# Two attention layers on one core: the next tile's scores ahead of the first half of a maximum

## The chip, the cores and the metric

The kernel runs on one core of one Trainium2 chip. The core has engines that work side by side, each through its own list of instructions in order: TensorE (PE, matmuls; its weight loads are shown as PEld), VectorE (DVE), ScalarE (ACT), GpSimd (POOL) and SyncE (SP), which issues the DMAs. They wait for each other by semaphores. The metric is the device time of one execution in microseconds, the median of several.

## The reference

Input x is 8 images of 512 channels by 32 x 32 = 1024 positions. The first layer is group norm, attention in 8 heads of 64 channels, a projection and the residual:

```python
xn = group_norm(x, norm_w, norm_b)
qkv = jnp.einsum('bchw,oc->bohw', xn, qkv_w)
q, k, v = jnp.split(qkv.reshape(Bx * NUM_HEADS, 3 * head_dim, N), 3, axis=1)
attn = jax.nn.softmax(jnp.einsum('bct,bcs->bts', q * scale, k * scale), axis=-1)
h = jnp.einsum('bts,bcs->bct', attn, v)
h = jnp.einsum('bchw,oc->bohw', h.reshape(Bx, Cx, Hx, Wx), proj_w) + proj_b[None, :, None, None]
return h + x
```

The second layer is attention over all positions in one head, whose queries and keys are the same 64 channels, and whose output is scaled by gamma and added to x:

```python
energy = jnp.einsum('bnd,bdm->bnm', q, k)
out = jnp.einsum('bcj,bij->bci', v, jax.nn.softmax(energy, axis=-1))
out = gamma[0] * out.reshape(b, c, h, w) + x
```

All of it is in 32-bit floats. The change is in the first layer's heads.

## The kernel before

The images are worked on one after the other: a prologue (v, q and k of the first two heads), the 8 heads, the projection, layer 1. To keep the accuracy of 32 bits, each operand is split into a high part that TensorE takes whole and a low part, the remainder; a product is then made of two or three matmuls of 128 x 512.

A head has 8 tiles (`ST`), and an image 64, numbered i = h * 8 + j. In a tile of head h:

- **Scores, S** (`head_scores`): four matmuls (L1440 and L1441 twice) into one of the two bank pairs s0 and s1, by the tile's parity. The second of each pair also subtracts the maximum of each query, which has therefore to be known before.
- **Exponentials**: ScalarE makes E's high part (L844, `eh`), and then the exponential in place in the score's own bank (L847). VectorE subtracts the one from the other to get the low part (L1159, `el`), in two halves, L0 and L1; the second one frees the bank (`drained`). So scores of tile i + 1 wait until the low part of tile i - 1 is finished.
- **E times V**: two matmuls with the high part (L1500, P0 and P1; in the last head L1517 and L1518), and two with the low part of the tile before (L1540).
- **The maximum**: exact maxima of the scores of a tile that comes seven tiles later (`MAX_AHEAD`): `max_part` multiplies 128 queries by the keys of one half of the positions (M0, `only=0`, and M1, `only=1`, both L1434), and VectorE reduces each half to a column (R0 and R1, L1104). Both halves go to the same bank, m1, one after the other. The last seven tiles of an image have no maximum to make.
- **A unit of other work** (`unit_of`): three matmuls of a later head's q and k (L1382 to L1384 with `w_qk`), in the last heads of the projection. When a q/k half is complete, ScalarE and VectorE split it (L838, L1093); a complete piece of the projection is added by VectorE (L1170). At a head's start and middle two matmuls more add the sums of E (L1549, L1551).

The order on each engine is written out by hand: the loops over h and j at the end of TensorE's `image` for TensorE, the loop over h and j in VectorE's `image` for VectorE, which per tile reads R0, L0, (a split or an addition), R1, L1. The programs are not looped on the chip; each engine goes through its list once. The functions that the change touches and those that it calls:

Of the kernel before, what the change touches and what calls it, by code (L numbers as in the profile page):

```python
# [10 lines left out]
ST = N // P  # L11

QT = ST // 2
HEADS = 8
# [82 lines left out]
def max_of(h, j):  # L97

    i = h * ST + j + MAX_AHEAD
    return divmod(i, ST) if i < HEADS * ST else None  # L100
# [76 lines left out]
def summed_tiles(h, n):  # L177

    return QT - n if h < LAST else 0
# [37 lines left out]
def attention_kernel(nc, x, wqk, wv, wv1, wp, wq1, pb, norm_w, norm_b, bv1, bq1, gamma, group, out):  # L217
    with ExitStack() as ctx:
# [96 lines left out]
        def half(n):  # L315
            return slice(n * HALF, (n + 1) * HALF)
# [1041 lines left out]
        def _(pe):  # L1358
# [11 lines left out]
            def wait_free(im, what, pair=None):  # L1370
                pe.wait_ge(drained[pair or pair_of(what)], use(im, what, pair))
# [4 lines left out]
            def fill(ins, what, pair=None):  # L1376
                ins.then_inc(filled[pair or pair_of(what)], 1)
# [37 lines left out]
            def max_part(im, h, t, only=None):  # L1415
                s = slot_of(h)
                uses = max_uses(h, t)
                for n in range(NH):
                    if only not in (None, n):
                        continue  # L1420
                    if h < HEADS:
                        if n == 0 and t % QT == 0:
                            pe.wait_ge(q_twin, 16 * (im * HEADS * NH + h * NH + t // QT + 1))
                        if t == 0:
                            pe.wait_ge(k_high_in, 16 * (im * HEADS * NH + h * NH + n + 1))
                            pe.wait_ge(k_low_in, 16 * (im * HEADS * NH + h * NH + n + 1))
                    elif t == 0:
                        wait_drained(im, ("g", n))
                    pair, what = uses[min(n, len(uses) - 1)]
                    if n == 0 or len(uses) > 1:  # L1430
                        wait_free(im, what)
                    ps = bank["acc"][:, half(n)] if pair == "acc" else misc(pair)
                    queries = slice(t // QT * HALF + t % QT, (t // QT + 1) * HALF, QT)
                    last = nc.tensor.matmul(ps, q_hh[s][:, queries], k_hl[s][:, half(n)], start=True, stop=True)  # L1434
                    if n == NH - 1 or len(uses) > 1:
                        fill(last, what)

            def scores(h, ps, keys, n):
                s = slot_of(h)
                nc.tensor.matmul(ps, k_hl[s][:, keys], q_hh[s][:, half(n)], start=True, stop=False)  # L1440
                return nc.tensor.matmul(  # L1441
                    ps, k_h1[h % 2][0 : D + 1, keys], q_lm[s][0 : D + 1, half(n)], start=False, stop=True
                )

            def key_tiles(j):

                n, pair = divmod(j, ST // NH)
                return ((2 * pair, n), (2 * pair + 1, n))

            def head_scores(im, h, j):  # L1450
                what = ("s", h, j)
                wait_free(im, what)
                if j % QT == 0:
                    pe.wait_ge(row_back[j // QT], 16 * (im * (HEADS + 1) + h + 1))
                if j == 0:
                    pe.wait_ge(qk_twin[h % 2], 16 * (im * (HEADS // 2) + h // 2 + 1))
                for a, (key, n) in enumerate(key_tiles(j)):
                    last = scores(h, bank[S[j % 2]][:, half(a)], slice(key * P, (key + 1) * P), n)
                fill(last, what)
# [20 lines left out]
            def image(b, last_image):  # L1480
                a_bank, b_bank = (bank["acc"][:, half(i)] for i in range(2))

                def head_sums(h, j):

                    i = h * ST + j
                    pe.wait_ge(e_hi, b * TILES + i + 1)
                    for a in range(2):
                        nc.tensor.matmul(b_bank[0 : D + 2, :], ones_after, eh[i % 2][:, half(a)], start=False, stop=False)

                def head_pv_hi(h, j, a):  # L1490
                    i = h * ST + j
                    n, t = divmod(j, QT)
                    if a == 0:
                        if i == 0:
                            wait_free(b, ("pv",))
                        if t == 0:
                            pe.wait_ge(a_taken, b * UNITS + NH * h + n)
                        pe.wait_ge(e_hi, b * TILES + i + 1)
                    key = key_tiles(j)[a][0]
                    last = nc.tensor.matmul(  # L1500
                        a_bank, head_high_v(h, key), eh[i % 2][:, half(a)], start=t == 0 and a == 0, stop=t == QT - 1 and a == 1
                    )
                    if a:
                        last.then_inc(hi_done, 1)

                def last_pv_hi(j, a):

                    i = LAST * ST + j
                    if (j, a) == (0, 0):
                        pe.wait_ge(a_taken, (b + 1) * UNITS)  # L1510
                    if (j, a) == (QT, 0):
                        pe.wait_ge(b_taken, (b + 1) * UNITS)
                    if a == 0:
                        pe.wait_ge(e_hi, b * TILES + i + 1)
                    key, n = key_tiles(j)[a]
                    ps, moving = bank["acc"][:, half(n)], eh[i % 2][:, half(a)]
                    nc.tensor.matmul(ps, head_low_v(LAST, key), moving, start=key == 0, stop=False)  # L1517
                    last = nc.tensor.matmul(ps[0:D, :], last_v_low(key), moving, start=False, stop=False)  # L1518
                    if a:
                        last.then_inc(hi_done, 1)  # L1520

                def last_pv_lo(j):
                    i = LAST * ST + j
                    wait_drained(b, ("s", LAST, j))
                    for a, (key, n) in enumerate(key_tiles(j)):
                        last = nc.tensor.matmul(
                            bank["acc"][:, half(n)], head_low_v(LAST, key), el[i % 2][:, half(a)],
                            start=False, stop=key == ST - 1,
                        )
                    last.then_inc(pv_done, 1)  # L1530
# [66 lines left out]
                def unit(work):  # L1597
                    if work and work[0] == "qk":
                        qk_part(b, *work[1:])
                    if work and work[0] == "proj":  # L1600
                        project_first(*work[1:])

                for h in range(HEADS):
                    for j in range(ST):
                        i = h * ST + j
                        maximum = max_of(h, j)
                        if maximum:
                            max_part(b, *maximum, only=0)
                        if i + 1 < HEADS * ST:
                            head_scores(b, *divmod(i + 1, ST))  # L1610
                        if h == LAST and j == QT:
                            last_pv_lo(j - 1)
                        if h == LAST:
                            last_pv_hi(j, 0)
                        else:
                            if j % QT >= summed_tiles(h, j // QT):
                                head_sums(h, j)
                            head_pv_hi(h, j, 0)
                        if maximum:
                            max_part(b, *maximum, only=1)  # L1620
                        if h == LAST:
                            last_pv_hi(j, 1)
                        else:
                            head_pv_hi(h, j, 1)
                        if h == LAST and j not in (0, QT):
                            last_pv_lo(j - 1)
                        elif i and j == 0 or h < LAST and j:
                            head_pv_lo(*divmod(i - 1, ST))
                        unit(unit_of(i))
                        if i and j == 0 or h < LAST and j == QT:  # L1630
                            head_summed(*divmod(i // QT - 1, NH))
                        if h == LAST and j in (QT + 1, QT + 2):
                            project_last(j - QT - 1, 0, 2)
# [79 lines left out]
                for n in range(NH):  # L1713
                    for j in range(ST):
                        i = n * ST + j
# [18 lines left out]
            for b in range(B):  # L1734
                image(b, b == B - 1)
                if b + 1 < B:
                    prologue(b + 1, PROLOGUE)
# [43 lines left out]
```

## Time and profile before

| | |
|---|---|
| median of 3 runs | 2805.45 us (2802.34 to 2807.01) |
| time of the profiled execution | 2808.24 us |
| its span, first to last instruction | 2806.2 us |
| TensorE busy, share of the span | 2744.7 us, 98% |
| VectorE | 2172.9 us, 77% |
| ScalarE | 1705.3 us, 61% |
| GpSimd | 1447.9 us, 52% |
| mean granted clock of TensorE | 0.997 |

The first two rows are times of whole executions; what lies between the profiled execution's time and its span, some 2 us, is ahead of the first instruction and behind the last. The busy shares are means over stages that differ. A matmul's row is longer than the time until the next one may start, so a busy TensorE can hide short pauses; times from start to start tell more.

### The profile page before, as it was taken

The page shows a single profiled execution, that of the slowest core. Times are in us where ns is not written, and L with a number is a line of the kernel's source. Part 1 is how long each engine was busy: PE and PEld are TensorE (multiplying, and loading weights), DVE is VectorE, ACT ScalarE, POOL GpSimd, SP SyncE. Part 2 cuts the span into 40 slices and gives each one's busy share as a digit, 9 for nine tenths or more (in the row PEclk, how much of TensorE's full clock was granted, in tenths as well). Part 3 has the DMA queues.
Part 4 walks back from the last instruction along what each step waited for, and adds up shares of the span by engine and source line. Part 5 has one row for each costly group of instructions (what it writes and reads, how often), then busy time and mean ns, then how long its engine had stood idle before and what let it go on. Part 6 is the DMA issues. An engine that isn't in the chain of part 4 may idle for free.

```text
span 2806.2 us, 35869 instructions
## 1 busy us (share of the span) xinstructions
PE 2744.7 (98%) x11600; PEld 2159.0 (77%) x11600; DVE 2172.9 (77%) x3454; ACT 1705.3 (61%) x2251; POOL 1447.9 (52%) x1143
## 2 busy tenths in 40 slices
PE   5999999999999999999999999999999999999997
PEld 4777887778877788777887778877788777877786
DVE  4788768887688877888768887688876887768875
ACT  3677437774377743776437864478644775458753
POOL 2687027870188602885038940388313882148811
PEclk9999999999999999999999999999999999999999
DMA  8353323533235322353124441254313443135420
GB/s 308 94 129 94 115 76 78 130 93 105 76 87 138 102 79 76 99 137 102 68 83 118 113 130 38 84 127 126 114 36 96 123 123 103 46 89 136 106 61 31
DMA packets 171354, 285.55 MB, mean 102 GB/s; under 512 B 71584, under 2 KB 71712, under 8 KB 167712
## 3 DMA queue, kind: packets, MB, share of 16 engines
q1 hardware_dynamic: 171168, 283.25, 36.7%
q8 instruction: 94, 1.54, 0.2%
q14 instruction: 92, 0.75, 0.1%
HBM read 135.08 MB, written 28.02 MB: 58 GB/s over the span
## 4 chain that ended last, share of the span: by engine, by line
PE 94%; DMA 2%; DVE 1%; ACT 1%; POOL 1%; issue 1%; SPq 1%; POOLq 0%; DVEq 0%; ACTq 0%
PE ps_s L1440 11%; PE ps_s L1441 9%; PE ps_misc L1434 8%; PE ps_acc L1540 7%; PE ps_acc L1500 7%; PE ps_misc L1382 6%; PE ps_misc L1384 6%; PE ps_misc L1383 6%; PE ps_s L1383 4%; PE ps_s L1382 4%; PE ps_s L1384 4%; PE ps_acc L1701 2%; PE ps_misc L1701 2%; PE ps_acc L1692 2%; PE ps_acc L1691 2%; PE ps_misc L1691 2%
## 5 line engine op out<-in xcount | busy, mean ns | idle before, releaser
L844 ACT ACTIVATE eh<-ps_s 128x1024 fp32r<-128x1024 f32 (+1 forms) x640 | 602.2, 941 | 473.3 <-PE ps_s L1441 466.0
L1104 DVE TENSOR_REDUCE mx_half<-ps_misc 128x1 f32<-128x512 f32 x992 | 681.0, 690 | 242.1 <-PE ps_misc L1434 212.2
L1159 DVE TENSOR_TENSOR el<-ps_s,eh 128x512 fp32r<-128x512 f32 x1024 | 694.3, 681 | 38.7 <-ACT ps_s L847 37.9
L847 ACT ACTIVATE ps_s<-ps_s 128x1024 f32<-128x1024 f32 (+1 forms) x640 | 599.2, 936 | 0.0
L721 POOL TENSOR_TENSOR e_add<-e_add,eh 128x512 f32<-128x512 f32 x336 | 433.5, 1290 | 84.9 <-ACT eh L844 67.1
L1440 PE MATMUL ps_s<-q_hh,k_hl 128*128 128x512 f32 x896 | 369.7, 413 | 10.7 <-DMA q_lm<-mx 7.6
L1441 PE MATMUL ps_s<-q_lm,k_h 65*128 65x512 f32 x896 | 356.5, 398 | 0.0
L1500 PE MATMUL ps_acc<-eh,v_all 128*128 128x512 f32 x896 | 355.0, 396 | 0.0
L721 POOL TENSOR_TENSOR hf<-hf,eh 128x512 f32<-128x512 f32 x224 | 289.1, 1291 | 17.6
L1434 PE MATMUL ps_misc<-k_hl,q_hh 128*128 128x512 f32 x736 | 289.5, 402 | 1.2 <-DVE mx_half L1104 1.2
L1540 PE MATMUL ps_acc<-el,v_all 128*66 128x512 f32 x896 | 279.6, 393 | 0.0
L1434 PEld LDWEIGHTS ps_misc<-k_hl,q_hh 128*128 128x128 f32 x736 | 224.6, 309 | 42.1 <-issue 4.3
L833 ACT ACTIVATE v_all<-ps_s 128x512 fp32r<-128x512 f32 x128 | 76.5, 598 | 295.8 <-PE ps_s L1384 295.8
L1382 PE MATMUL ps_misc<-xh,w_qk 128*128 128x512 f32 x576 | 233.3, 405 | 11.1 <-DVE xl L1069 9.4
L1383 PE MATMUL ps_misc<-xl,w_qk 128*128 128x512 f32 x576 | 227.6, 395 | 0.0
L1384 PE MATMUL ps_misc<-xh,w_qk 128*128 128x512 f32 x576 | 227.5, 395 | 0.0
L1440 PEld LDWEIGHTS ps_s<-q_hh,k_hl 128*128 128x128 f32 x896 | 169.4, 189 | 74.7 <-DVE el L1159 18.7
L691 POOL TENSOR_TENSOR gm<-gm 128x4 f32<-128x4 f32 x8 | 8.1, 1019 | 423.8 <-DVE gm L1057 423.8
L803 POOL TENSOR_TENSOR x_mid<-hl_f,x_mid 128x512 f32<-128x512 f32 x32 | 54.2, 1707 | 303.0 <-DVE hl_f L1282 303.0
L718 POOL TENSOR_TENSOR e_add<-eh 128x512 f32<-128x512 f32 x56 | 72.4, 1292 | 261.3 <-ACT eh L844 258.2
L1383 PE MATMUL ps_s<-w_v,xh 128*128 128x512 f32 x512 | 200.4, 391 | 0.0
L1382 PE MATMUL ps_s<-w_v,xh 128*128 128x512 f32 x512 | 200.3, 391 | 0.0
(175 smaller groups left out, 5643.0 us busy)
## 6 DMA issues: line engine op xcount, KB each, us to landing
w_qk<-qk_hl SPq DMA_DIRECT2D x70, 512.0 KB, 4.5
w_v<-v_hl SPq DMA_DIRECT2D x22, 1024.0 KB, 5.6
x_in<-in_x SPq DMA_DIRECT2D x8, 2048.0 KB, 8.5
x_mid<-in_x SPq DMA_DIRECT2D x32, 512.0 KB, 4.0
out<-x_mid SPq DMA_DIRECT2D x16, 1024.0 KB, 4.4
ha_other<-ha SPq DMA_DIRECT2D x112, 128.0 KB, 3.3
ha<-rden_row SPq DMA_DIRECT2D x112, 128.0 KB, 3.2
k_hl<-q_hh SPq DMA_DIRECT2D x96, 128.0 KB, 2.3
```

Of the source, the lines that this page charges most:

```text
L721: added(nc.gpsimd.tensor_tensor(total, total, e[:, half(a)].bitcast(F32), ALU.add))
L844: nc.scalar.activation(eh[i % 2][:, 0:width], src, ACT.Exp, scale=scale).then_inc(e_hi, 1)
L847: nc.scalar.activation(src, src, ACT.Exp, scale=scale).then_inc(e_full, 1)
L1104: drain(nc.vector.reduce_max(mx_half[h % 2][:, t, n : n + 1], misc(pair), AX_X), what)
L1159: low = nc.vector.tensor_tensor(el[i % 2][:, c], bank[S[j % 2]][:, c], eh[i % 2][:, c].bitcast(F32), ALU.subtract)
L1382: nc.tensor.matmul(ps, w_high, m_high, start=start, stop=False)
L1383: nc.tensor.matmul(ps, w_high, m_low, start=False, stop=False)
L1384: return nc.tensor.matmul(ps, w_low, m_high, start=False, stop=stop)
L1434: last = nc.tensor.matmul(ps, q_hh[s][:, queries], k_hl[s][:, half(n)], start=True, stop=True)
L1440: nc.tensor.matmul(ps, k_hl[s][:, keys], q_hh[s][:, half(n)], start=True, stop=False)
L1441: return nc.tensor.matmul(ps, k_h1[h % 2][0 : D + 1, keys], q_lm[s][0 : D + 1, half(n)], start=False, stop=True)
L1500: last = nc.tensor.matmul(a_bank, head_high_v(h, key), eh[i % 2][:, half(a)], start=t == 0 and a == 0, stop=t == QT - 1 and a == 1)
```

## The change

In each tile of the heads, TensorE now multiplies the four scores of the next tile first and the first half of the maximum after them. All semaphores, counts and banks are as they were, and so are the lists of the other four engines.

```diff
                     for j in range(ST):
                         i = h * ST + j
                         maximum = max_of(h, j)
+                        if i + 1 < HEADS * ST:
+                            head_scores(b, *divmod(i + 1, ST))
                         if maximum:
                             max_part(b, *maximum, only=0)
-                        if i + 1 < HEADS * ST:
-                            head_scores(b, *divmod(i + 1, ST))
                         if h == LAST and j == QT:
                             last_pv_lo(j - 1)
```

TensorE's list in one tile in the middle of a head, before (`ps_misc` is the bank m1 in rows of L1434, m0 in those of L1382 to L1384; in brackets stand the semaphores that an instruction waits for, `m1_drained` being what the reduction of the half before raises, `s1_drained` what the low part L1 raises):

```order
L1434 MATMUL ps_misc<-k_hl,q_hh 128x512 [waits m1_drained]
L1440 MATMUL ps_s<-q_hh,k_hl 128x512 [waits s1_drained]
L1441 MATMUL ps_s<-q_lm,k_h 128x512
L1440 MATMUL ps_s<-q_hh,k_hl 128x512
L1441 MATMUL ps_s<-q_lm,k_h 128x512
L1500 MATMUL ps_acc<-eh,v_all 128x512 [waits e_hi,a_taken]
L1434 MATMUL ps_misc<-k_hl,q_hh 128x512 [waits m1_drained]
L1500 MATMUL ps_acc<-eh,v_all 128x512
L1540 MATMUL ps_acc<-el,v_all 66x512 [waits s1_drained]
L1540 MATMUL ps_acc<-el,v_all 66x512
L1382 MATMUL ps_misc<-xh,w_qk 128x512
```

The same tile in TensorE's list after the change:

```order
L1440 MATMUL ps_s<-q_hh,k_hl 128x512 [waits s1_drained]
L1441 MATMUL ps_s<-q_lm,k_h 128x512
L1440 MATMUL ps_s<-q_hh,k_hl 128x512
L1441 MATMUL ps_s<-q_lm,k_h 128x512
L1434 MATMUL ps_misc<-k_hl,q_hh 128x512 [waits m1_drained]
L1500 MATMUL ps_acc<-eh,v_all 128x512 [waits e_hi,a_taken]
L1434 MATMUL ps_misc<-k_hl,q_hh 128x512 [waits m1_drained]
L1500 MATMUL ps_acc<-eh,v_all 128x512
L1540 MATMUL ps_acc<-el,v_all 66x512 [waits s1_drained]
L1540 MATMUL ps_acc<-el,v_all 66x512
L1382 MATMUL ps_misc<-xh,w_qk 128x512
```

Between the two halves of a maximum stood five matmuls and stands one; ahead of the first half now stand the scores with their wait. VectorE's list, here from the low half of one tile to that of the next but one, is the same before and after:

```order
L1104 TENSOR_REDUCE mx_half<-ps_misc 128x1 [waits m1_filled]
L1159 TENSOR_TENSOR el<-ps_s,eh 128x512 [waits pv_done,e_full]
L1104 TENSOR_REDUCE mx_half<-ps_misc 128x1 [waits m1_filled]
L1159 TENSOR_TENSOR el<-ps_s,eh 128x512
L1104 TENSOR_REDUCE mx_half<-ps_misc 128x1 [waits m1_filled]
L1159 TENSOR_TENSOR el<-ps_s,eh 128x512 [waits pv_done,e_full]
L1093 TENSOR_TENSOR q_lm<-ps_misc,q_hh 128x512 [waits qk_hi]
L1104 TENSOR_REDUCE mx_half<-ps_misc 128x1 [waits m1_filled]
L1159 TENSOR_TENSOR el<-ps_s,eh 128x512
```

Nothing moved there; the reductions alternate with the low halves, and the second tile shown has the split of a q/k half in its middle.

## Rows read from the trace of the kernel before

**Rows 1.** Waits of PE, whole run: who waited <- for whom: us, times, longest.

```profile
PE ps_s L1440 <- DMA q_lm<-mx: 7.6, 4, 4.7
...
PE ps_misc L1434 <- DVE mx_half L1104: 1.2, 7, 0.2
```

**Rows 2.** Waits of PE's weight loads, whole run.

```profile
PEld ps_s L1440 <- DVE el L1159: 23.3, 82, 0.5
```

**Rows 3.** Window of image 4's tiles with a maximum: length, then busy us, clock, DMA.

```profile
1113.50:1297.80 184.30, 184.13 (x768) 141.07 (x767) 155.24 (x261) 144.44 (x178) 156.26 (x121) 1.00 0.43 106
```

**Rows 4.** Timeline of PE (start, length): M0 of image 4's tiles 0, 48, 56.

```profile
1113.55 0.40 PE L1434 MATMUL ps_misc<-k_hl,q_hh 128*128 128x512 f32 x1
...
1270.57 0.40 PE L1434 MATMUL ps_misc<-k_hl,q_hh 128*128 128x512 f32 x1
...
1297.78 0.39 PE L1434 MATMUL ps_misc<-k_hl,q_hh 128*128 128x512 f32 x1
```

**Rows 5.** Timeline of all engines, an ordinary tile of image 4.

```profile
1158.53 0.39 PE L1383 MATMUL ps_misc<-xl,w_qk 128*128 128x512 f32 x1
...
1158.76 0.40 PE L1384 MATMUL ps_misc<-xh,w_qk 128*128 128x512 f32 x1
...
1158.99 0.40 PE L1434 MATMUL ps_misc<-w_v 128*128 128x512 f32 x1
...
1159.43 0.69 DVE L1104 TENSOR_REDUCE mx_half<-ps_misc 128x1 f32<-128x512 f32 x1 [0.33 <-PE ps_misc L1434]
...
1160.04 0.68 DVE L1159 TENSOR_TENSOR el<-ps_s,eh 128x512 fp32r<-128x512 f32 x1
...
1160.45 0.40 PE L1434 MATMUL ps_misc<-w_v 128*128 128x512 f32 x1
```

**Rows 6.** Timeline of all engines, a tile with a split, and the next one's start.

```profile
1176.27 0.68 DVE L1159 TENSOR_TENSOR el<-ps_s,eh 128x512 fp32r<-128x512 f32 x1
...
1176.87 0.68 DVE L1093 TENSOR_TENSOR q_lm<-ps_misc,q_hh 128x512 fp32r<-128x512 f32 x1
...
1177.47 0.68 DVE L1104 TENSOR_REDUCE mx_half<-ps_misc 128x1 f32<-128x512 f32 x1
...
1178.07 0.68 DVE L1159 TENSOR_TENSOR el<-ps_s,eh 128x512 fp32r<-128x512 f32 x1
...
1178.80 0.19 PEld L1440 LDWEIGHTS ps_s<-w_v 128*128 128x128 f32 x1 [0.29 <-DVE el L1159]
...
1179.84 0.40 PE L1500 MATMUL ps_acc<-eh,v_all 128*128 128x512 f32 x1
```

**Rows 7.** Timeline of all engines, image 2, where a maximum's load waits for a reduction.

```profile
428.31 0.68 DVE L1104 TENSOR_REDUCE mx_half<-ps_misc 128x1 f32<-128x512 f32 x1
...
429.11 0.31 PEld L1434 LDWEIGHTS ps_misc<-k_hl,q_hh 128*128 128x128 f32 x1 [0.56 <-issue]
...
429.77 0.69 DVE L1104 TENSOR_REDUCE mx_half<-ps_misc 128x1 f32<-128x512 f32 x1 [0.17 <-PE ps_misc L1434]
```

**Rows 8.** Groups of VectorE in the window of rows 3: busy us, mean ns | idle before.

```profile
L1159 DVE TENSOR_TENSOR el<-ps_s,eh 128x512 fp32r<-128x512 f32 x112 | 76.3, 681 | 0.3 <-ACT ps_s L847 0.3
L1093 DVE TENSOR_TENSOR q_lm<-ps_misc,q_hh 128x512 fp32r<-128x512 f32 x8 | 5.5, 681 | 0.0
L1170 DVE SCALAR_TENSOR_TENSOR x_mid<-ps_misc,cols,x_mid 128x512 f32<-128x512 f32 x4 | 3.0, 742 | 0.0
```

**Rows 9.** Windows near the program's start, columns as in rows 3.

```profile
72.00:74.00 2.00, 1.96 (x9) 1.43 (x7) 1.20 (x2) 0.47 (x1) 0.00 (x0) 1.00 0.94 196
74.00:78.00 4.00, 0.00 (x0) 0.00 (x0) 1.82 (x2) 0.13 (x1) 0.00 (x0) 0.98 1.04 256
78.00:84.00 6.00, 5.31 (x13) 4.19 (x14) 1.29 (x2) 1.94 (x2) 1.27 (x1) 0.50 0.10 39
```

## The prediction

> **What bounds the kernel now.** I read three views: the waits of TensorE, to see whether any engine holds it up; then the busy time of the stretch that the edit touches; then the timeline of single tiles there, instruction by instruction, because the edit changes an order and nothing else.
>
> TensorE is the bound. Apart from the program's start, before any head, its matmuls wait only some microseconds for anyone: 1.2 us at the maximum's matmul for VectorE's reduction, 7.6 us at a score for a DMA [rows 1], and its weight loads 23.3 us at a score for the last low half [rows 2]. In the fourth image's head tiles TensorE is busy 184.13 us of 184.30, VectorE 155.24, GpSimd 156.26, ScalarE 144.44 [rows 3]. The reader is to see two things: nothing waits, but VectorE has only 16% left, so an order in which VectorE and TensorE wait for each other in turn would show at once.
>
> The pace: the first half of maximum 0 starts at 1113.55, that of tile 48 at 1270.57, that of tile 56 (the last of an image) at 1297.78 [rows 4]: 56 tiles in 184.23 us, 3.29 us each. An image has 57 tiles with a maximum, the eight images 456.
>
> **What the change does to a tile.** I call the halves of the maximum M0 and M1, their reductions R0 and R1, the four score matmuls S, the halves of E's product with V P0 and P1, the two subtractions that give the low half L0 and L1. M0 and M1 write the same bank m1. So M1 waits until R0 has read it, and M0 until the previous R1 has. In the order of before, four scores and P0 stand between M0 and M1; afterwards P0 alone. VectorE's order stays R0, L0, R1, L1. S waits for the previous tile's L1, as its bank is L1's source.
>
> *The cover that goes.* In an ordinary tile of before, M0 starts at 1158.99, R0 at 1159.43 (0.44 later), and R0 takes 0.69; M1 starts at 1160.45 [rows 5]. R0 is done at 1160.12, 0.33 before M1 is due: S and P0 hide it. Behind P0 alone M1 would be due two matmuls, some 0.47 us, after M0, and R0 ends 1.13 after M0. M1 is therefore late in all 456 tiles, and behind it in TensorE's queue stand P1, two low-half products, three projection matmuls and the next S.
>
> *What is late next.* If only that were lost, TensorE would make it up against VectorE's idle time. It can't, because S now stands ahead of M0. R0 can't start until S and M0 have run, S can't start until the previous L1 has ended, and L1 stands behind R0, L0 and R1 on VectorE. Before, R0 was fed while S still waited; now one tile's whole VectorE work and TensorE's S and M0 stand in one ring. I add up the ring from one L1's end to the next:
>
> - L1's end to S's weight load 0.05: L1 starts at 1178.07 and takes 0.68, the load starts at 1178.80. From there to the fifth matmul 1.04 (1178.80 to 1179.84), with the 0.11 that a first load in the open costs [rows 6]. M0 takes that fifth place: 1.09.
> - M0 to R0 0.44, R0 itself 0.69 [rows 5]: 2.22.
> - R0's end to R1. The nearest row is the same matmul waiting for the same reduction in the second image: the reduction ends at 428.99, the next one starts at 429.77, 0.78 later. But its load starts 0.12 after the end where S's load needs 0.05, and that M0 waits for three semaphores more. I take 0.05 and the 0.66 from load to reduction (429.11 to 429.77) [rows 7]: 0.71. The low bound takes S's open load in its place: 0.05 + 0.11 + 0.44 = 0.60. The sum is 2.93. L0 runs in this time (0.61 after R0's start, and 0.60 long) and costs nothing in an ordinary tile.
> - R1 to L1 0.61, as R0 to L0 (1159.43 to 1160.04) [rows 5], L1 0.68: 4.22 us for a tile.
>
> Two kinds of tile are longer. Where VectorE also splits a q/k half or adds a projection, R0, L0, that work and R1 follow each other at 0.60 (1176.27, 1176.87, 1177.47) [rows 6], so R1 starts 0.61 + 0.60 + 0.60 = 1.81 after R0 and not 1.40: 0.41 more, in two tiles of each of the first six heads (the row shown has 8 of an image's 12) and, with an operation 0.06 longer (742 ns against 681), 0.47 in four tiles of the seventh [rows 8]. Where TensorE adds the two matmuls of the sums at a head's start and middle, the eight matmuls from P1 to S take 1.86 at 0.23 each (1158.53 to 1158.76) [rows 5] behind some 0.45 for M1's open load, 2.3 in all; VectorE's branch from that load, 0.66 + 0.61 + 0.68 + 0.05 + 0.11, is 2.1. That is 0.2 more, twice a head.
>
> *The sum.* A head becomes 8 x 4.22 + 2 x 0.41 + 2 x 0.2 = 35.0 us, the seventh 33.8 + 4 x 0.47 + 0.4 = 36.0; 56 tiles 246.0 against 184.2, so 61.8 more. The 57th tile has only the local wait, 1.13 + 0.05 + 0.22 for the open load - 0.47 = 0.93. That is 62.7 an image, 502 for eight. Some 3 us of the score's DMA waits [rows 1] vanish in slower tiles. 499 us, with 2808.24 the time of the profiled execution, makes 3307; the median of the three runs shown is 2.8 lower, so 3304.
>
> ScalarE and GpSimd don't become late: their 144 and 156 us [rows 3] get 246 us to run in. The exponentials gain from the earlier scores nothing that anybody waits for.
>
> A rule of the Trainium skill would make it cheaper: the page "TensorE: Matmul & The Clock Gate", section "Step-by-step: what each phase is for", says that TensorE pulls weight loads ahead of matmuls in flight. If M1's and S's loads were already done when the wait ends, the ring would lose 0.11 at S and about 0.19 at M1 (then L0 on VectorE decides), some 115 us in all, and the time would be 3190. The trace disagrees for a load whose matmul waits: S's starts 0.05 behind the end of L1 [rows 6].
>
> **The rivals.**
> - *Only the local wait.* M1 is late by 0.93 in each tile, but L1 ends before TensorE comes to S, so no ring closes: 456 x 0.93 = 424, 3229. For it: between M1 and S stand six matmuls. Against it: they need 0.45 + 1.39 = 1.84 from M1's load, and L1's way to S 2.11. It decides at 2.11 < 1.84. Loads done ahead would end near here too. Together 0.06.
> - *Faster.* R0 could be done when TensorE comes to M1, so that the earlier S is all that happens; then at most the 23.3 us of waits at the score's load [rows 2] go: 2782. It needs M0's start to the bank's release under 0.47; the rows make it 1.18. 0.02.
> - *The clock falls.* In these heads it is granted in full, 1.00 [rows 3], 2.4 GHz. At the start TensorE ran until 74 us, was idle for 4 us, and then had 0.50, 1.2 GHz: 13 matmuls in 5.31 busy us, 0.41 each [rows 9]. With that clock in all heads a tile takes 13 x 0.41 + 0.8 for M1 = 6.1, 2.8 more than now: about 4090. It decides whether idle pieces of 0.9 us do what 4 us did; no row of before has them in a row. The Trainium skill has a case of it: "TensorE: Matmul & The Clock Gate", section "A second HAM failure mode: psum-queue depth-cycling", tells of a kernel that cycles through PSUM and in which small pauses between groups of matmuls made the clock go down and up. No trace here shows that. 0.04.
> - *No change*: the order of instructions does change, and no row hides 1.1 us; 0.01.
>
> **How the numbers follow.** The ring has 0.84, and 0.03 stays for a slower end that I don't see (a release that takes 0.12 and not 0.05 at S as well). Its own range: with 0.60 for R0 to R1, 0.11 less in the three quarters of tiles that are ordinary, 38 us less, 3266; with 0.78, 24 more, and with 0.12 at every S 32 more, 3360. The range handed in, 3245 to 3358, reaches half way to the local wait. A change of 0.2%, 5.6 us, is about what a measurement of this kernel can tell from none: faster 0.02, same 0.01, slower 0.97.
>
> **What the profile after would show.** TensorE waits at L1434 for VectorE's reduction 400 times and more, 0.6 to 0.9 us each as the view shows them; its waits for L1159 at the score's load become a matter of nearly every ordinary tile; tiles of 4.2 us, 4.6 with a split; TensorE busy far under 98%, clock still 1.00; VectorE waiting for nothing but M0 and M1. If scores hardly wait, it was the local wait; if the heads' tiles are under 3.9 us, the release of M1 costs less than its row; a granted clock under 1.00 in the heads is the third rival.

## The result and the profile after

| | before | after |
|---|---|---|
| median | 2805.22 us (2802.34 to 2807.01, 4 runs) | 3305.98 us (3304.84 to 3306.70, 4 runs) |
| profiled execution, its span | 2808.24, 2806.2 us | 3306.24, 3304.1 us |
| granted clock of TensorE, mean | 0.997 | 0.997 |

The ratio is 1.178, 95% interval 1.177 to 1.180: the change costs 501 us. Ratios compare fast executions alone; one execution among the runs below was slow (10786 us, in the kernel of before with VectorE's order changed) and is left out of its ratio. The page of the changed kernel says at once what kind of loss it is. First the busy times and shares, then the chain of work that ended last:

```profile
PE 2985.1 (90%) x11600; PEld 2128.7 (64%) x11600; DVE 2167.6 (66%) x3454; ACT 1713.5 (52%) x2251; POOL 1442.4 (44%) x1143
...
PE 76%; DVE 18%; issue 3%; DMA 1%; POOL 1%; SPq 0%; ACT 0%; POOLq 0%; DVEq 0%; ACTq 0%
```

No engine has got more work: VectorE's 2167.6 us and GpSimd's 1442.4 are those of before within 6 us. But VectorE now holds 18% of the chain, where on the page of before it held 1%. Neither engine is the bound; they wait for each other. (TensorE's 2985.1 us are 240 more than before with the same 11600 matmuls. Rows that overlap count once, and at every pause they overlap less; and the mean row of L1434 has grown from 402 to 496 ns, that of L1440 from 413 to 429, as a row begins with its weight load where that stands in the open.)

The waits of TensorE's matmuls and, in the second block, of its weight loads in the changed kernel (who waited, for whom: us, times, longest):

```profile
PE ps_misc L1434 <- DVE mx_half L1104: 223.5, 400, 0.7
PE ps_s L1440 <- DVE el L1159: 32.9, 136, 0.5
...
PE ps_s L1440 <- DMA q_lm<-mx: 5.0, 1, 5.0
```

```profile
PEld ps_misc L1434 <- DVE mx_half L1104: 366.4, 400, 1.1
PEld ps_s L1440 <- DVE el L1159: 181.2, 344, 0.9
PEld ps_misc L1434 <- issue: 58.5, 56, 1.1
```

Against [rows 1, 2]: the maximum's wait for its own reduction was 1.2 us in 7 places; now 400 loads wait for it, and the 56 put down to "issue" are the same wait, where the load waits for more than one semaphore. That is all 456 tiles, 366.4 + 58.5 = 424.9 us. The scores' wait for the low half has gone from 82 times and 23.3 us to 344 times and 181.2 us: all tiles but the 112 with the sums. The load's wait is the one to read; at the matmul a part of the wait is hidden behind the row of the matmul before, which is still running.

The same stretch as [rows 3], image 4's tiles with a maximum, and the two ends of it as in [rows 4]: a window (length, busy us of PE, PEld, DVE, ACT, POOL, clock, DMA share, GB/s), and TensorE's timeline.

```profile
1300.10:1546.40 246.30, 213.82 (x768) 137.34 (x768) 154.17 (x260) 145.31 (x178) 156.58 (x122) 1.00 0.31 80
```

```profile
1300.17 0.40 PE L1434 MATMUL ps_misc<-k_hl,q_hh 128*128 128x512 f32 x1
...
1546.37 0.40 PE L1434 MATMUL ps_misc<-k_hl,q_hh 128*128 128x512 f32 x1
```

56 tiles take 246.20 us where they took 184.23: 61.97 more. Over all eight images these tiles take 1970.2 us where they took 1477.7 (in three images of before they took some 1.6 us longer than in image 4): 492.5 of the 498 us between the two profiled executions. The other 5 lie outside them, where the 57th tile's late M1 is. The clock is granted in full, 2.4 GHz.

One tile in the middle, from the low half L1 of one tile to that of the next (timeline of all engines; start, length):

```profile
1333.22 0.68 DVE L1159 TENSOR_TENSOR el<-ps_s,eh 128x512 fp32r<-128x512 f32 x1
...
1333.96 0.19 PEld L1440 LDWEIGHTS ps_s<-q_hh,k_hl 128*128 128x128 f32 x1 [0.67 <-DVE el L1159]
...
1335.01 0.40 PE L1434 MATMUL ps_misc<-k_hl,q_hh 128*128 128x512 f32 x1
...
1335.45 0.69 DVE L1104 TENSOR_REDUCE mx_half<-ps_misc 128x1 f32<-128x512 f32 x1 [1.55 <-PE ps_misc L1434]
...
1336.06 0.68 DVE L1159 TENSOR_TENSOR el<-ps_s,eh 128x512 fp32r<-128x512 f32 x1
...
1336.20 0.31 PEld L1434 LDWEIGHTS ps_misc<-k_hl,q_hh 128*128 128x128 f32 x1 [0.99 <-DVE mx_half L1104]
...
1336.66 0.39 PE L1500 MATMUL ps_acc<-eh,v_all 128*128 128x512 f32 x1
...
1336.86 0.69 DVE L1104 TENSOR_REDUCE mx_half<-ps_misc 128x1 f32<-128x512 f32 x1
...
1337.46 0.68 DVE L1159 TENSOR_TENSOR el<-ps_s,eh 128x512 fp32r<-128x512 f32 x1
```

The reader is to follow the hand from engine to engine: L1 ends at 1333.90, the scores' load opens at 1333.96, M0 starts at 1335.01 behind them, R0 at 1335.45 after VectorE has idled 1.55 us; R0 ends at 1336.14, M1's load opens at 1336.20, R1 starts at 1336.86, the next L1 at 1337.46. From L1 to L1 4.24 us, in which VectorE and TensorE wait for each other in turn.

VectorE's reductions in the window of [rows 3], before (busy us, mean ns | idle before and its releasers):

```profile
L1104 DVE TENSOR_REDUCE mx_half<-ps_misc 128x1 f32<-128x512 f32 x112 | 77.3, 690 | 28.3 <-PE ps_misc L1434 24.7
```

And VectorE's groups in the window after, to be held against this line and [rows 8]:

```profile
L1104 DVE TENSOR_REDUCE mx_half<-ps_misc 128x1 f32<-128x512 f32 x112 | 77.2, 690 | 91.3 <-PE ps_misc L1434 87.1
L1159 DVE TENSOR_TENSOR el<-ps_s,eh 128x512 fp32r<-128x512 f32 x112 | 76.1, 680 | 0.0
```

Its operations take what they took; it waits for the maxima and for nothing else, 91.3 us instead of 28.3. The 63 us more are about the 62 by which the window has grown.

### The profile page after: what moved, and what is told of

Read it like the earlier page. It is cut to its first block, busy times and chain, and to the rows that moved or that the text cites. A ratio compares the mean times of both kernels' runs of the same rounds, so it can differ in the third digit from the quotient of the medians.

```text
span 3304.1 us, 35869 instructions
## 1 busy us (share of the span) xinstructions
PE 2985.1 (90%) x11600; PEld 2128.7 (64%) x11600; DVE 2167.6 (66%) x3454; ACT 1713.5 (52%) x2251; POOL 1442.4 (44%) x1143
## 4 chain that ended last, share of the span: by engine, by line
PE 76%; DVE 18%; issue 3%; DMA 1%; POOL 1%; SPq 0%; ACT 0%; POOLq 0%; DVEq 0%; ACTq 0%
PE ps_s L1440 11%; PE ps_misc L1434 10%; DVE mx_half L1104 10%; PE ps_s L1441 8%; DVE el L1159 5%; PE ps_acc L1540 4%; PE ps_misc L1382 4%; PE ps_misc L1383 4%; PE ps_misc L1384 4%; PE ps_s L1383 4%; PE ps_s L1382 4%; PE ps_s L1384 4%; PE ps_acc L1500 2%; PE ps_acc L1701 2%; PE ps_misc L1701 2%
## 5 line engine op out<-in xcount | busy, mean ns | idle before, releaser
L1434 PE MATMUL ps_misc<-k_hl,q_hh 128*128 128x512 f32 x736 | 358.3, 496 | 163.8 <-DVE mx_half L1104 160.2
L1434 PEld LDWEIGHTS ps_misc<-k_hl,q_hh 128*128 128x128 f32 x736 | 224.5, 309 | 322.4 <-DVE mx_half L1104 263.6
L1440 PE MATMUL ps_s<-q_hh,k_hl 128*128 128x512 f32 x896 | 384.1, 429 | 34.0 <-DVE el L1159 25.6
L1440 PEld LDWEIGHTS ps_s<-q_hh,k_hl 128*128 128x128 f32 x896 | 169.3, 189 | 178.9 <-DVE el L1159 132.4
L1382 PE MATMUL ps_misc<-xh,w_qk 128*128 128x512 f32 x576 | 237.3, 412 | 11.0 <-DVE xl L1069 9.4
L1384 PE MATMUL ps_misc<-xh,w_qk 128*128 128x512 f32 x576 | 225.8, 392 | 0.0
L1382 PE MATMUL ps_s<-w_v,xh 128*128 128x512 f32 x512 | 200.4, 391 | 0.0
L1384 PE MATMUL ps_s<-w_v,xl 128*128 128x512 f32 x512 | 200.0, 391 | 0.0
## 6 DMA issues: line engine op xcount, KB each, us to landing
ha_other<-ha SPq DMA_DIRECT2D x112, 128.0 KB, 2.8
ha<-rden_row SPq DMA_DIRECT2D x112, 128.0 KB, 3.1
k_hl<-q_hh SPq DMA_DIRECT2D x96, 128.0 KB, 2.3
```

The lines of the kernel that those rows point to most:

```text
L1382: nc.tensor.matmul(ps, w_high, m_high, start=start, stop=False)
L1384: return nc.tensor.matmul(ps, w_low, m_high, start=False, stop=stop)
```

## The experiments

Two theories were tested. The **ring**: the loss is the way round from L1 over scores, M0, R0, M1 and R1 to L1. The **local wait**: the loss is M1 waiting for R0, and the scores' waits only follow from it; this is more than the rival of that name in the prediction, which had no ring and 3229 us. In the diffs, lines that only move are shown at their new and old place; ratios are to the kernel before, run on the same chip.

**The low half ahead of the second reduction.** The changed kernel; VectorE's list alone is edited:

```diff
+                        head_exp_lo(h, j, 1)
                         if maximum:
                             row_max(b, *maximum, only=1)
-                        head_exp_lo(h, j, 1)
```

> The changed kernel, but VectorE makes the second low half L1 ahead of the second reduction R1 (R0, L0, split, L1, R1). TensorE's list is that of the changed kernel: M1 still stands one matmul behind M0. Ring theory (the tile's time is the way round from L1 through the scores, M0, R0, M1 and R1 back to L1): R1 leaves the ring, L1 ends before TensorE comes to the scores, and only M1's late start is left, 13 matmuls at 0.232 and 0.93 us, 3.95 us for an ordinary tile; about 3174 us. Rival, the local wait (all of the 500 us is M1 waiting for R0, 1.1 us a tile, and scores wait for nothing that counts): M0, R0 and M1 stand as before, so no change, 3306 us.

Measured 3179.81 us, ratio 1.133 (1.131 to 1.135): 126 us of the 500 are back, with TensorE's list untouched. The weight loads' waits:

```profile
PEld ps_misc L1434 <- DVE mx_half L1104: 366.5, 400, 1.1
PEld ps_misc L1434 <- issue: 58.6, 56, 1.1
```

M1 waits exactly as long as in the changed kernel, 425 us, and the scores' wait for the low half, 181.2 us there, is no longer among the waits. So the local wait alone is not the loss, and the scores' waits don't follow from it: they come from R1 standing ahead of L1 in VectorE's list. By this run 374 us are the late M1 and 126 the ring that it closes with the scores.

That order of VectorE is no gain by itself. The same edit in the kernel of before:

> The kernel of before with VectorE's L1 ahead of R1 (the VectorE part of the first experiment alone). It tells whether that order is a gain by itself. Ring theory: in the order of before there is no ring to open, and R1 comes later, so M0 of the next tile waits for the bank: about 2890 us, slower. If the order of VectorE were better in itself by the 130 us that the first experiment is expected to win, this would be under 2805 us.

Measured 2882.87 us, ratio 1.027 (1.025 to 1.029), slower, within 8 us of the expectation. M0 waits for the bank, as expected; in the kernel of before such loads wait 0.2 us, once, and 4.3 us that are put down to "issue":

```profile
PEld ps_misc L1434 <- DVE mx_half L1104: 115.2, 336, 0.7
```

**The second half behind the low products.** The changed kernel, M1 moved down behind P1 and the two low products, which are three matmuls (the expectation says four; its 1.16 us are right):

```diff
                         if h == LAST:
                             last_pv_hi(j, 0)
...
-                        if maximum:
-                            max_part(b, *maximum, only=1)
...
                             head_pv_lo(*divmod(i - 1, ST))
+                        if maximum:
+                            max_part(b, *maximum, only=1)
                         unit(unit_of(i))
```

> The changed kernel with M1 four matmuls later, behind P1 and the two low products. Ring theory: M1's load still opens when R0 ends, and R1 still comes 0.71 us behind R0; the ring keeps its 4.2 us, only the tiles with the sums (4.4) lose 0.2; the wait moves from M1 (0.24 us left) to the scores; about 3277 us. Rival, the local wait: M1 is due 1.16 us behind M0 and starts 1.40 behind it, 0.24 us in each of 456 tiles: 2805 + 109 = about 2914 us.

Measured 3284.88 us, ratio 1.170 (1.169 to 1.172). Its loads' waits:

```profile
PEld ps_s L1440 <- DVE el L1159: 407.1, 456, 1.1
PEld ps_misc L1434 <- DVE mx_half L1104: 117.7, 336, 0.8
PEld ps_misc L1434 <- issue: 22.7, 56, 0.4
```

M1's wait falls from 425 to 140 us, and the time by 21. What is taken from it comes back at the scores, 181.2 to 407.1 us, and the rest of it at the loads of the unit (L1382), behind VectorE's splits and additions: 49 to 104 us. This is the clearest sign of a ring: to shorten a wait inside it moves the wait.

**The low products into the ring.** The changed kernel; the two low products stand between the scores and M0:

```diff
                             head_scores(b, *divmod(i + 1, ST))
+                        if h == LAST and j not in (0, QT):
+                            last_pv_lo(j - 1)
+                        elif i and j == 0 or h < LAST and j:
+                            head_pv_lo(*divmod(i - 1, ST))
                         if maximum:
                             max_part(b, *maximum, only=0)
...
-                        if h == LAST and j not in (0, QT):
-                            last_pv_lo(j - 1)
-                        elif i and j == 0 or h < LAST and j:
-                            head_pv_lo(*divmod(i - 1, ST))
                         unit(unit_of(i))
```

> The changed kernel with the two low products moved from behind P1 to between the scores and M0. M0, P0 and M1 stand as near as in the changed kernel, and no instruction is added. Ring theory: two matmuls, 0.47 us, come into the ring of every tile; 4.68 us for an ordinary tile, some 180 us more than the changed kernel: about 3485 us. Local wait: M1 waits as long as before, no change, 3306 us.

Measured 3513.87 us, ratio 1.252 (1.250 to 1.254): 208 us more than the changed kernel, with the same instructions.

```profile
PEld ps_misc L1434 <- DVE mx_half L1104: 367.0, 400, 1.1
PEld ps_s L1440 <- DVE el L1159: 328.3, 456, 0.9
...
PEld ps_acc L1540 <- ACT k_h_f L905: 24.6, 48, 0.5
```

M1's wait is the same again. Ordinary tiles take 4.70 us by the starts of their scores. Of the 29 us beyond the expectation two pieces can be named. The last row is new: in 48 tiles the low products wait for a copy of ScalarE (L905), and as they now stand in the ring, such a tile takes 4.97 us and not 4.70 from M0 to M0, 13 us in all. Some 10 more are the clock, told of below.

**Half of the scores ahead.** The changed kernel with M0 in the middle of the scores:

```diff
                     last = scores(h, bank[S[j % 2]][:, half(a)], slice(key * P, (key + 1) * P), n)
+                    if a == 0 and between:
+                        max_part(im, *between, only=0)
...
                         if i + 1 < HEADS * ST:
-                            head_scores(b, *divmod(i + 1, ST))
-                        if maximum:
-                            max_part(b, *maximum, only=0)
+                            head_scores(b, *divmod(i + 1, ST), maximum)
```

> The changed kernel with two of the four score matmuls ahead of M0 and two behind it. Ring theory: 0.47 us leave the ring (two score matmuls) and M1's late start shrinks by the same; 3.75 us for an ordinary tile, about 3091 us, some 57% of the loss kept. Local wait: the three matmuls between the halves leave 0.46 of 0.93 us, 2805 + 0.46 x 456 = about 3015 us.

Measured 3092.26 us, ratio 1.102 (1.100 to 1.103), a microsecond from the ring's number and 77 from the other.

**The halves near, the scores behind them.** The kernel of before as M0, P0, M1, S, P1:

```diff
                             max_part(b, *maximum, only=0)
-                        if i + 1 < HEADS * ST:
-                            head_scores(b, *divmod(i + 1, ST))
...
                         if maximum:
                             max_part(b, *maximum, only=1)
+                        if i + 1 < HEADS * ST:
+                            head_scores(b, *divmod(i + 1, ST))
```

> The kernel of before with the four scores moved behind M1 instead of ahead of M0: M0, P0, M1, S, P1. The halves are as near to each other as in the changed kernel, but M0 no longer stands behind the scores. Ring theory: no ring, the late M1 alone, about 3.95 us for an ordinary tile: 3166 us. Rival, the local wait as the whole of the loss: 3306 us. Third theory, that what costs is the scores' place ahead of M0 and not the nearness of the halves: about 2805 us.

Measured 3203.22 us, ratio 1.141 (1.140 to 1.143): 37 above the ring's number, 103 under the local wait's, and nowhere near the third. For the 37 there is a cause that I had not seen:

```profile
PEld ps_misc L1434 <- DVE mx_half L1104: 253.7, 288, 1.0
PEld ps_acc L1500 <- ACT ha L893: 128.0, 104, 1.3
```

P0 now stands ahead of the scores, and in the tiles 0 and 4 of a head it waits for ScalarE's copy of the last sum (`copy_a`, L893). On ScalarE that copy stands behind both exponentials of the scores that TensorE has just made, and P0 no longer has four score matmuls to let it pass. This wait is 128.0 us, while M1's loads wait 253.7 and 56.0 (put down to "issue"), 310 instead of 425 us. The experiment thus shows that the near halves, with that copy, cost some 400 us without a ring; its number is not pure.

**Without the second half.** M1 and R1 are left out of the heads' tiles, in the kernel of before and in the changed one, so that no M1 can wait (`max_uses` gives one use, `max_part` skips the second half, the maximum is taken of the first):

> The kernel of before without the second half of the maximum in the heads' tiles (M1 and R1 are left out where they go through bank m1; the maximum is then that of the first half of the keys, so part of the computation is missing). It is the base for the next one. One matmul and one reduction less in 456 tiles: TensorE stays the bound, 12 matmuls a tile, about 2690 us.

> The same omission in the changed kernel: no M1, so nothing waits for R0 in the tile, but the scores still stand ahead of M0. Ring theory: a shorter ring is left, L1 to scores and M0 1.09, M0 to R0 0.44, then R0, L0 and L1 0.61 + 0.60 + 0.68: 3.42 us for an ordinary tile, 4.1 with a split, against some 2.8 and 3.2 with the scores behind M0; about 2958 us, some 270 more than the other. Local wait: without M1 there is no wait, both the same within a few us.

Measured 2734.28 us (ratio 0.975, 0.973 to 0.976) and 2958.83 us (1.054, 1.053 to 1.056). The scores' place alone costs 225 us, where the local wait allows none. That is more than the 126 above, which are what the ring adds to tiles that the late M1 has already made longer. The second number is the ring's to a microsecond; the first is 44 above the expectation. I put that down to GpSimd and ScalarE, for whom the shorter tile now waits, but no run tests it. The loads' waits of the first, whose lines are shifted by two:

```profile
PEld ps_acc L1553 <- POOL e_low L727: 40.9, 85, 1.0
PEld ps_acc L1502 <- ACT ha L893: 31.0, 40, 1.0
```

and of the second:

```profile
PEld ps_s L1442 <- DVE el L1159: 221.3, 319, 1.3
```

**The other way round.** If it is the ring, the scores should go later, not earlier. The kernel of before as M0, P0, S, M1, P1:

```diff
                             max_part(b, *maximum, only=0)
-                        if i + 1 < HEADS * ST:
-                            head_scores(b, *divmod(i + 1, ST))
...
                             head_pv_hi(h, j, 0)
+                        if i + 1 < HEADS * ST:
+                            head_scores(b, *divmod(i + 1, ST))
                         if maximum:
```

> The other way round from the change: the scores one matmul later, M0, P0, S, M1, P1, with five matmuls still between M0 and M1. Ring theory: L1 gets one matmul more (0.23 us) until the scores want it; the waits at the scores' load (23 us in the trace of before) go, about 2796 us, 0.3% under before. Local wait: M0 and M1 are as far apart as before, no change, 2805 us.

Measured 2887.76 us, ratio 1.029 (1.028 to 1.031), slower by 82: a miss of both theories.

```profile
PEld ps_acc L1500 <- ACT ha L893: 93.9, 104, 1.0
...
PEld ps_s L1440 <- DVE el L1159: 2.8, 16, 0.2
```

The scores' wait did fall, from 23.3 to 2.8 us; but P0 waits for ScalarE's copy, 0.9 us in 104 tiles, as above. To tell that copy from a general lateness, P0 was put ahead in the other tiles only (the same edit under `if j % QT`):

> The kernel of before with P0 ahead of the scores, but not in the tiles 0 and 4 of a head, where P0 opens a new sum and has to wait for ScalarE's copy of the last one. Theory of the failed experiment with P0 ahead in all tiles: that copy stands behind the exponentials of the scores that P0 now precedes, and its wait is the whole loss of 83 us; without it about 2802 us, no measurable change. Rival: P0 ahead makes the scores and their exponentials late everywhere; six tiles in eight then keep the loss, 2805 + 62 = about 2867 us.

Measured 2803.63 us, ratio 0.9994 (0.9985 to 1.0003), no change: the copy was the loss. The scores' waits stand as in [rows 2] (22.9 us, 80 times). In the trace of before, 56 of the 82 are in tile 4 of a head, behind the split that makes the L1 before them late, 16 in tiles 2 and 6 of the seventh head, 8 in tile 1 of the first and 2 elsewhere. Tile 0 has none, though the next expectation supposes it.

**A version that beats both.** In tiles 0 and 4 the unit goes ahead of the scores instead, and M1 ahead of P0; in the others P0 goes ahead of the scores:

```diff
+                        early = h < LAST and j % QT == 0
                         if maximum:
                             max_part(b, *maximum, only=0)
-                        if i + 1 < HEADS * ST:
+                        if early:
+                            unit(unit_of(i))
+                        if (early or h == LAST) and i + 1 < HEADS * ST:
                             head_scores(b, *divmod(i + 1, ST))
+                        if early:
+                            max_part(b, *maximum, only=1)
...
-                        if maximum:
+                        if h < LAST and not early:
+                            head_scores(b, *divmod(i + 1, ST))
+                        if maximum and not early:
                             max_part(b, *maximum, only=1)
...
-                        unit(unit_of(i))
+                        if not early:
+                            unit(unit_of(i))
```

> A candidate that should beat both: tiles 1 to 3 and 5 to 7 of a head as M0, P0, S, M1, P1; tiles 0 and 4, whose scores wait for an L1 that a split has made late, as M0, three unit matmuls, S, M1, P0, P1. The halves stay five and eight matmuls apart. Ring theory: L1 gets one matmul more in six tiles and three more in two, so the waits at the scores go: about 2780 us, 0.9% under before. Local wait: M1 hides R0 in both, no change, 2805 us.

Measured 2791.62 us, ratio 0.9946 (0.9933 to 0.9958): faster than before by half a per cent, small but outside the interval, and 12 us less than hoped.

```profile
PEld ps_acc L1551 <- POOL e_low L727: 14.5, 47, 0.7
...
PEld ps_s L1440 <- DVE el L1159: 2.8, 16, 0.2
```

The 23.3 us at the scores are down to 2.8, and 14.5 us have come in at the sums' loads, which wait for GpSimd's part of them, nearly all in tile 4. The sums stand as many matmuls behind M0 as before. In the one such tile that I followed, GpSimd starts that part straight behind its operation before, as it did, but 1.88 us after M0 and not 1.48: TensorE has got faster there and GpSimd has not. A change to GpSimd's list, which would test it, was not run.

## Why the prediction was right, and where its prices were off

- *M1 is late in all tiles, by 0.93*: late in all, but not by as much in all. From M0 to the matmul behind M1, measured against the usual interval of 0.233 us, it is 0.95 in 392 tiles. In the last tile of seven heads, 56 in all, two matmuls of the sums (L1488) stand between the halves as well, and it is 0.48; in the other 8 it is 0.71. That is 406 us and not 424. The loads' waits are 0.93 on the mean (424.9 us in 456), but they start to count at the end of the load before: that this is the forecast's number is chance. The ring doesn't contain what stands between the halves, so the sum did not suffer.
- *The ring closes*: shown by VectorE's list alone (126 us back with M1's wait unchanged), by the wait that moves from M1 to the scores, and by two matmuls in the ring that cost 208 us.
- *Its terms*: L1 to M0 1.11 (1.09 forecast), M0 to R0 0.44 (0.44), R0 0.69 (0.69), R0's end to R1 0.72 (0.71, from the one row that was near), R1 to L1 0.60 (0.61), L1 0.68. An ordinary tile takes 4.23 to 4.24 us (4.22), one with a split 4.62 (4.63), one with sums 4.41 (4.42); 56 tiles 246.2 (246.0). The score's DMA waits fell from 7.6 to 5.0 us, as supposed.
- *A term that was left out*: in tile 1 of a head M1 waits for three semaphores, its load opens 0.11 and not 0.05 after R0, and the tile takes 4.30. It is one tile in eight, 4 us in all. I had that price in the rows of image 2 and took it out for every tile.
- *The total*: 3304 against 3305.98 is closer than its parts. The tile 1 that was left out adds 4 us, and image 4 stood for all eight, though three of them were 1.6 us slower before. Such errors of either sign came to nearly nothing, which is luck.
- *The rivals*: the price of the local wait, 3229 us, was too high. With the ring opened by VectorE's list the kernel takes 3180. There M1's late start is 406 us, as in the changed kernel, and it also covers pauses that the tiles of before had: what TensorE's start-to-start intervals hold above 0.233 us was 52 us before, in the 56 tiles of all eight images, and beside M1 some 20 are left. Those 32 us off the 406 leave the 374 that the run costs. The forecast did not look at what the 0.93 would replace.
- *Weight loads done ahead*: M1's and the scores' loads open 0.06 after VectorE's end in the tile above, never before it, so the saving worked out for them isn't there. A load whose matmul waits for nobody does open ahead: P0's in that tile at 1335.02, P0 itself at 1335.25. The Trainium skill's page "TensorE: Matmul & The Clock Gate", section "Step-by-step: what each phase is for", says that TensorE pulls weight loads ahead of matmuls in flight. The trace agrees for such loads as P0's and not for those that wait.

## What to carry to other kernels

Two short waits of two engines on each other can be harmless one by one and closed into a ring by one instruction that is put ahead of another; then add up the ring, as it, and no engine's busy time, sets the pace. Ask of an instruction that is to go ahead what it waits for, and who stands behind it in the queue: a wait at the head of the queue is shared by all of them. A producer that hands a buffer to a slow reader wants as many independent instructions between its two turns as the reader takes, and a reordering that looks free on one engine is tested cheaply by moving one instruction on the other.

## What the runs showed that I had not expected

The clock did fall in one kernel, the one with the low products in the ring, though no pause of TensorE in the heads came near the 4 us that preceded the fall in [rows 9]; the waits listed there are at most 1.1 us. Windows of that kernel in its head tiles, columns as above:

```profile
1175.00:1184.50 9.50, 7.60 (x27) 4.32 (x26) 5.79 (x10) 5.06 (x6) 5.90 (x5) 1.00 0.64 179
1184.50:1187.90 3.40, 3.09 (x8) 1.68 (x6) 0.70 (x2) 1.94 (x2) 1.30 (x2) 0.50 0.54 125
1187.90:1197.00 9.10, 7.43 (x26) 4.65 (x26) 5.13 (x9) 3.73 (x5) 5.15 (x5) 1.00 0.21 45
```

For a short stretch TensorE has 0.50, 1.2 GHz, and then 1.00 again. Ahead of it stand tiles of this kernel with their two waits, the last of them made longer by an addition of VectorE. There are eight such stretches in the heads, each of 3.4 us, and each begins in the scores behind a tile in which VectorE also splits or adds, 5.1 to 5.5 us from scores to scores; most such tiles are followed by none. The tile that begins there takes some 5.9 us instead of 4.7, about 10 us in the program, and the mean clock is 0.994 against 0.997. In the tiles ahead of each stretch TensorE never let more than 1.04 us pass from one start to the next. The changed kernel, with tiles of 4.2 to 4.75 us, has no such stretch. What sets the clock off here was not tested.

The Trainium skill tells of a like case ("TensorE: Matmul & The Clock Gate", section "A second HAM failure mode: psum-queue depth-cycling"): small pauses between groups of matmuls, and a clock that goes down and up. The trace of this one kernel agrees, with pauses of some 1 us. The third rival thus did not come in for the changed kernel; in a kernel with tiles half a microsecond longer it took the eight stretches, and nowhere the whole of the heads.
